# Expert gates by a hyperbolic tangent, an early table load, and a norm that reads PSUM

### What does this kernel compute?

```python
def _L1_ffn_ref(x, Wg, bg, W1, W2):            # 8 experts, 2 chosen, rank 64, SCALING = 2
    logits = xf @ Wg.T + bg
    top_gates, top_idx = jax.lax.top_k(logits, K)
    top_gates = jax.nn.softmax(top_gates, axis=-1)
    h = jax.nn.gelu(jnp.einsum('nd,erd->enr', xf, W1), approximate=False)
    eout = SCALING * jnp.einsum('enr,edr->ned', h, W2)
    sel = jnp.take_along_axis(eout, top_idx[:, :, None], axis=1)
    out = jnp.sum(top_gates[:, :, None] * sel, axis=1)
...
            h = a * jax.nn.gelu(g, approximate=False)      # feed-forward, each of 2 layers
```

### What does the change do?

The gates of the two chosen logits a and b, by softmax 1/(1+exp(b-a)) and so on, become 1 + tanh((2l - (a+b))/2) for the chosen l and 0 for the others, which is twice the softmax, so the factor 2, the sum and its reciprocal go. The tangent is evaluated behind Gelu. Gelu's table set is loaded by hand ahead of the wait for the hidden values, in the experts and in the feed-forward. The last norm reads the product from PSUM; the scaled copy in SBUF is gone.

```diff
+GELU_AND_TANH = "gelu_and_others"
...
-        def dve_close(lane, here):
-            dve_stats(lane, here)
+        def dve_close(lane, here, block):
+            dve_stats(lane, block)
             yield
-            dve_scale(lane, here, here)
+            dve_scale(lane, here, block)
...
+            act.preload_act_table_set(GELU_AND_TANH)
             act.wait_ge(*at("pe.hidden"))
             for c, (lo, n) in enumerate(CHUNKS):
                 mark = act.activation(gate[0:n, c, :], ..., ACT.Gelu,
...
         def act_experts(lane):
-            act.wait_ge(*at("dve.rest"))
-            for i in range(TPS):
-                mark = act.activation(exps[:, i, :, :], three[:, i, :, :], ACT.Exp, bias=negative[:, i:i + 1], scale=1.0)
-            mark.then_inc(*did("act.e"))
+            act.preload_act_table_set(GELU_AND_TANH)
             act.wait_ge(*at("pe.hid"))
             act.activation(hid, both(lane), ACT.Gelu).then_inc(*did("act.hid"))
+            act.wait_ge(*at("dve.distance"))
+            act.activation(tangent, distance, ACT.Tanh, scale=0.5).then_inc(*did("act.tangent"))
             act.preload_act_table_set(LOG_AND_EXP)
...
         def dve_experts(lane, here):
-            dve.tensor_scalar(negative, three[:, :, 2, 0], -1.0, None, ALU.mult)
-            dve.memset(three[:, :, 2, 2:EXPERTS], LOWEST).then_inc(*did("dve.two"))
+            dve.tensor_tensor(both_sum, two[:, :, 0], two[:, :, 1], ALU.add)
+            dve.memset(two[:, :, 2:EXPERTS], LOWEST).then_inc(*did("dve.two"))
             dve.wait_ge(*at("dve.two"))
-            for i in range(TPS):
-                mark = dve.match_replace(three[:, i, 1, :], three[:, i, 2, :], three[:, i, 0, :], LOWEST)
+            dve.scalar_tensor_tensor(out=distance, in0=logits, scalar=2.0, in1=bc(both_sum, EXPERTS), op0=ALU.mult,
+                                     op1=ALU.subtract).then_inc(*did("dve.distance"))
+            for i in range(TPS):
+                mark = dve.match_replace(rest[:, i, :], two[:, i, :], logits[:, i, :], LOWEST)
             mark.then_inc(*did("dve.rest"))
+            dve.wait_ge(*at("dve.rest"))
+            dve.tensor_tensor(chosen, logits, rest, ALU.not_equal).then_inc(*did("dve.chosen"))
             yield
             yield
-            dve.wait_ge(*at("act.e"))
-            dve.tensor_tensor(gates, exps[:, :, 0, :], exps[:, :, 1, :], ALU.subtract).then_inc(*did("dve.gates"))
-            dve.tensor_tensor(total, exps[:, :, 2, 0], exps[:, :, 2, 1], ALU.add).then_inc(*did("dve.total"))
+            dve.wait_ge(*at("act.tangent"))
+            dve.wait_ge(*at("dve.chosen"))
+            dve.scalar_tensor_tensor(out=gates, in0=tangent, scalar=1.0, in1=chosen, op0=ALU.add, op1=ALU.mult).then_inc(*did("dve.gates"))
             dve.wait_ge(*at("dve.gates"))
             dve.wait_ge(*at("act.hid"))
             by_e = hid.rearrange("p i (e r) -> p i e r", r=RANK)
             dve.tensor_tensor(by_e, by_e, bc(gates, RANK), ALU.mult).then_inc(*did("dve.weighted"))
-            dve.wait_ge(*at("dve.total"))
-            dve.reciprocal(total, total).then_inc(*did("dve.share"))
...
-            dve.wait_ge(*at("pe.out"))
-            dve.wait_ge(*at("dve.share"))
-            for i in range(TPS):
-                mark = dve.tensor_scalar(here[:, i, :], b0[:, i * P:(i + 1) * P], total[:, i:i + 1], 2.0, ALU.mult, ALU.mult)
-            mark.then_inc(*did("dve.here"))
-            dve.wait_ge(*at("dve.here"))
...
                 yield from dve_experts(lane, here)
-                yield from dve_close(lane, here)
+                dve.wait_ge(*at("pe.out"))
+                yield from dve_close(lane, here, psum[:, 2 * lane, 0:SEQ].rearrange("p (i d) -> p i d", i=TPS))
```

More of the change, by code:

```diff
@@ L1405, in d_views @@
             hid, hid_t = (work[lane][:, n, :].rearrange("p (i c) -> p i c", i=TPS) for n in range(2))
[L1407 to L1410, removed]
+            by_tile = [work[lane][:, 2, 16 * n:16 * n + 16].rearrange("p (i e) -> p i e", i=TPS) for n in range(7)]
+            return hid, hid_t, by_tile, work[lane][:, 2, 128:128 + TPS]
         def pe_experts(lane, here):
@@ L1414, in pe_experts @@
             b0, two, hT = psum[:, 2 * lane, :], both(lane), feats[lane]
-            hid, hid_t, three, exps, gates, by_row = d_views(lane)
+            hid, hid_t, by_tile, both_sum = d_views(lane)
             pe.wait_ge(*at("dve.scaled"))
@@ L1447, in act_experts @@
             did, at = seq.of(lane)
-            hid, hid_t, three, exps, gates, (negative, total) = d_views(lane)
+            hid, hid_t, (logits, rest, two, distance, tangent, chosen, gates), both_sum = d_views(lane)
             act_turn(lane, False)
@@ L1469, in dve_experts @@
             b0 = psum[:, 2 * lane, :]
-            hid, hid_t, three, exps, gates, (negative, total) = d_views(lane)
+            hid, hid_t, (logits, rest, two, distance, tangent, chosen, gates), both_sum = d_views(lane)
             yield
             dve.wait_ge(*at("pe.logits"))
-            dve.tensor_tensor(three[:, :, 0, :], b0[:, 0:TPS * EXPERTS].rearrange("p (i e) -> p i e", i=TPS),
+            dve.tensor_tensor(logits, b0[:, 0:TPS * EXPERTS].rearrange("p (i e) -> p i e", i=TPS),
                               d_bg[:, :].unsqueeze(1).broadcast_to([P, TPS, EXPERTS]), ALU.add).then_inc(*did("dve.logits"))
@@ L1478, in dve_experts @@
             for i in range(TPS):
-                mark = dve.max(three[:, i, 2, :], three[:, i, 0, :])
+                mark = dve.max(two[:, i, :], logits[:, i, :])
             mark.then_inc(*did("dve.greatest"))
             dve.wait_ge(*at("dve.greatest"))
-            dve.tensor_scalar(negative, three[:, :, 2, 0], -1.0, None, ALU.mult)
-            dve.memset(three[:, :, 2, 2:EXPERTS], LOWEST).then_inc(*did("dve.two"))
+            dve.tensor_tensor(both_sum, two[:, :, 0], two[:, :, 1], ALU.add)
+            dve.memset(two[:, :, 2:EXPERTS], LOWEST).then_inc(*did("dve.two"))
             dve.wait_ge(*at("dve.two"))
+            dve.scalar_tensor_tensor(out=distance, in0=logits, scalar=2.0, in1=bc(both_sum, EXPERTS), op0=ALU.mult,
+                                     op1=ALU.subtract).then_inc(*did("dve.distance"))
             for i in range(TPS):
-                mark = dve.match_replace(three[:, i, 1, :], three[:, i, 2, :], three[:, i, 0, :], LOWEST)
+                mark = dve.match_replace(rest[:, i, :], two[:, i, :], logits[:, i, :], LOWEST)
             mark.then_inc(*did("dve.rest"))
+            dve.wait_ge(*at("dve.rest"))
+            dve.tensor_tensor(chosen, logits, rest, ALU.not_equal).then_inc(*did("dve.chosen"))
             yield
             yield
-            dve.wait_ge(*at("act.e"))
-            dve.tensor_tensor(gates, exps[:, :, 0, :], exps[:, :, 1, :], ALU.subtract).then_inc(*did("dve.gates"))
-            dve.tensor_tensor(total, exps[:, :, 2, 0], exps[:, :, 2, 1], ALU.add).then_inc(*did("dve.total"))
+            dve.wait_ge(*at("act.tangent"))
+            dve.wait_ge(*at("dve.chosen"))
+            dve.scalar_tensor_tensor(out=gates, in0=tangent, scalar=1.0, in1=chosen, op0=ALU.add, op1=ALU.mult).then_inc(*did("dve.gates"))
             dve.wait_ge(*at("dve.gates"))
@@ L1566, in dve_sequences @@
                 dve.wait_ge(*at("dve.here"))
-                yield from dve_close(lane, here)
+                yield from dve_close(lane, here, here)
                 yield from dve_open(lane, x, here)
```

### What did one profiled run look like?

How to read it: one execution, slowest core, us unless ns; L and a number is a source line. 1 busy time by engine, 2 the same in 40 slices (tenths; PEclk the granted TensorE clock), 3 DMA queues, 4 the chain that set the end, 5 groups by cost and what they waited for, 6 DMA issues and landing times.

```text
span 3029.8 us, 57255 instructions
## 1 busy us (share of the span) xinstructions
PE 2685.1 (89%) x21315; PEld 2159.4 (71%) x21315; DVE 1995.9 (66%) x6285; ACT 1943.2 (64%) x4614; POOL 1263.4 (42%) x1316
## 2 busy tenths in 40 slices
PE   5998999999999999998889877998879988699886
PEld 3667888888888888887667655776547775477754
DVE  5886767777777777777666557565565655666554
ACT  4764554555555555545678777786767868688684
POOL 2433444444444444445754108551065710558100
PEclk9999999999999999999899988998989989899997
DMA  5551010110110010100000000000000000000000
GB/s 171 189 204 43 29 36 28 34 32 29 33 32 29 29 36 29 32 26 1 1 1 1 1 3 6 1 1 1 3 6 1 1 1 1 6 3 1 1 1 7
DMA packets 72006, 82.86 MB, mean 27 GB/s; under 512 B 6832, under 2 KB 54064, under 8 KB 71728
## 3 DMA queue, kind: packets, MB, share of 16 engines
q1 hardware_dynamic: 71728, 79.20, 7.9%
HBM read 43.52 MB, written 35.65 MB: 26 GB/s over the span
## 4 chain that ended last, share of the span: by engine, by line
PE 61%; ACT 16%; DVE 11%; issue 3%; POOL 2%; POOLq 0%; DVEq 0%
PE psum L519 10%; PE psum L524 10%; PE psum L907 4%; PE psum L961 3%; ACT work L1037 3%; PE psum L1300 3%; PE psum L1190 3%; ACT work L1343 2%; PE psum L1309 2%; ACT work L1348 2%; PE psum L491 2%; PE psum L976 2%; PE psum L944 2%; PE psum L499 2%; PE psum L554 2%
## 5 line engine op out<-in xcount | busy, mean ns | idle before, releaser
L772 POOL TENSOR_TENSOR work<-work 128x544 f32<-128x544 f32 (+1 forms) x384 | 444.5, 1161 | 611.2 <-DVE work L687 566.5
L519 PE MATMUL psum<-work 128*128 128x136 f32 x3072 | 421.9, 282 | 23.5 <-DVE work L693 22.7
L524 PE MATMUL psum<-work 128*128 128x136 f32 x3072 | 431.8, 285 | 7.8 <-DVE work L687 7.6
L524 PEld LDWEIGHTS psum<-work 128*128 128x128 f32 x3072 | 380.9, 190 | 53.1 <-issue 38.5
L519 PEld LDWEIGHTS psum<-work 128*128 128x128 f32 x3072 | 381.6, 190 | 41.6 <-DVE work L693 30.9
L618 ACT ACTIVATE work<-work 128x544 f32<-128x544 f32 (+1 forms) x320 | 184.8, 589 | 331.0 <-DVE work L693 331.0
L687 DVE SCALAR_TENSOR_TENSOR work<-work,psum 128x544 f32<-128x544 f32 x384 | 275.8, 718 | 105.6 <-PE psum L519 103.8
L693 DVE SCALAR_TENSOR_TENSOR work<-psum,work 128x544 f32<-128x544 f32 x320 | 229.9, 722 | 129.9 <-PE psum L524 91.8
L1037 ACT ACTIVATE work<-work,small 128x128 f32<-128x128 f32 (+1 forms) x512 | 222.2, 511 | 31.1 <-DVE small L1090 30.9
L877 DVE CUSTOM_DVE_ANT_0 work<-psum,c_bias 128x128 f32<-128x128 f32 (+1 forms) x512 | 151.9, 354 | 133.8 <-PE psum L1300 133.7
L961 PE MATMUL psum<-values,work 128*128 128x65 f32 x1024 | 166.7, 288 | 51.8 <-ACT work L1042 51.1
(11 more groups left out here) (247 smaller groups left out, 6144.1 us busy)
## 6 DMA issues: line engine op xcount, KB each, us to landing
k_turn<-gram SPq DMA_DIRECT2D x64, 256.0 KB, 2.8
k_turn<-kern SPq DMA_DIRECT2D x64, 256.0 KB, 2.8
kern<-work SPq DMA_DIRECT2D x32, 256.0 KB, 2.5
gram<-work SPq DMA_DIRECT2D x32, 256.0 KB, 2.8
kern<-q_turn SPq DMA_DIRECT2D x32, 256.0 KB, 2.4
gram<-k_turn SPq DMA_DIRECT2D x32, 256.0 KB, 2.8
stream<-in_x SPq DMA_DIRECT2D x4, 512.0 KB, 6.2
x<-in_x SPq DMA_DIRECT2D x16, 128.0 KB, 2.4
```

The source lines that it names most:

```text
L519: mm = pe.matmul(out_of(j), st[:, j, 0:P], st[:, j, :], start=True, stop=True)
L524: mm = pe.matmul(out_of(j), diff[:, j, 0:P], diff[:, j, :], start=True, stop=True)
L772: pool.tensor_tensor(lin[:, :, columns], part[:, :, columns], diff[:, :, columns], ALU.subtract).then_inc(*did("pool.lin"))
```

### What were the times without the change?

| | before |
|---|---|
| median of 3 runs | 3040.04 us (3032.59 to 3048.59) |
| the profiled execution: time, span | 3031.08 us, 3029.8 us |
| TensorE matmul, busy | 2685.1 us, 89% |
| VectorE, busy | 1995.9 us, 66% |
| ScalarE, busy | 1943.2 us, 64% |
| GpSimd, busy | 1263.4 us, 42% |
| granted TensorE clock, mean | 0.953 of full speed |

### What was expected?

A dependent chain of one sequence bounds the end; before that four sequences share in-order queues, TensorE 89% busy. Gains of 2.0 us (last stage), 3 us (others) and nothing (feed-forward) take 5 off 3040: 3035 us, 8 in 10 between 3020 and 3047.

### Faster or slower?

Change in run time: +0.27%.

| | before | after |
|---|---|---|
| median of 20 runs each | 3039.22 us (3022.56 to 3055.51) | 3048.03 us (3039.09 to 3062.37) |
| the profiled execution: time, span | 3031.08 us, 3029.8 us | 3045.88 us, 3044.6 us |
| ScalarE, VectorE busy | 1943.2, 1995.9 us | 1939.2, 1986.9 us |
| TensorE matmul, busy | 2685.1 us | 2702.8 us |
| granted TensorE clock, mean | 0.953 | 0.947 |

After to before is 1.0027, 95% interval 1.0014 to 1.0039: slower by 8.2 us (4.3 to 11.9; the two medians are 8.8 us apart), with less work on ScalarE and VectorE, the same matmuls on TensorE, and a lower mean clock for them.

The account below looks back on a forecast made before the run.

Parts of the forecast that it names:

- The last stage gives about 2.0 us: Last experts stage: Gelu some 2.0 us earlier, net about 1.4 after tangent and gate product; scalings leaving save 0.61 us.
- In the feed-forward the moved load is worth nothing: 32 feed-forward stages: ScalarE idled only 0.6 us in all before the loads, so moving them gains nothing.
- In the other stages some 0.2 us is gained in each, 3 us in all, since ScalarE is late: Other experts stages: early load hides nothing, exponentials' saving returns behind Gelu; scaling's removal, mostly off the path, leaves 0.2 us each.
- The strongest slower way: All 16 experts stages: tangent and gate product hold up VectorE's queue behind Gelu, about 0.9 us each, nothing back: 3054 us.
- The gain was weighed against the spread of the times before: Whole kernel: the summed gain of 5 us off 3040 is less than the earlier times' spread, 3032.6 to 3048.6 us.

### Why was the prediction wrong?

It said 3035 us, 3020 to 3047, by a gain of 5 us; measured were 3048.03 us against 3039.22, by the ratio of 1.0027 a loss of 8.2 us.

The main cause is TensorE's clock. A round is the time from the experts stage of one sequence to that of the next in its lane; there are three of them, and each takes 396 us instead of 392.5. The added 3.4 us lie almost wholly in two stretches of local attention, far from the changed lines, in which the same matmuls run at a granted clock of 0.90 instead of 0.95 and 1.00 (34.64 us for 32.91, and 33.66 for 30.36). The last stretch of the round gives 1.90 us back, and the one with the changed experts stages takes 0.27 us more. Three rounds cost 10.4 us, the end of the kernel gives back 2.4 us, and what is left, 8.0 us in the profiles from the first Gelu of an experts stage to the end (1251.4 us for 1243.4), agrees with the measured 8.2 us. Two things show that the clock does it, and not the time of the new instructions. The kernel before with two fills of 0.27 us in each experts stage, and nothing of the change in it, had its experts stretch grow by 0.14 us and its rounds by 3.4 us to 396, with the same stretches of local attention at 0.90, and its median lost 9.5 us (ratio 1.0046, 1.0025 to 1.0067). And in ten profiled executions of eight kernels the second of these stretches took 30.4 us at 1.00 wherever the rounds were of 392.5 us, and 33.7 us at 0.90 wherever they were of 396.

- **The last stage gives about 2.0 us.** Right: it went from 16.11 to 13.69 us, 2.4 us less, of which about 0.2 are a different clock in it. The load is finished before the hidden values come, Gelu starts 2.02 us behind the start of the product that makes them instead of 4.00, and the scaling is gone. The tangent was cheaper than thought, 0.21 us for 0.30.
- **In the feed-forward the moved load is worth nothing.** Right: the load's idle time is 0.6 us in all in both kernels; it had already gone ahead of the wait for the hidden values.
- **In the other stages some 0.2 us is gained in each, 3 us in all, since ScalarE is late.** This step failed, twice. First, it priced ScalarE's queue and left out VectorE's: two new operations of 0.17 us stand there ahead of the next lane's norm, which ScalarE's copy and then TensorE wait for, and TensorE's pause grew from 1.41 to 1.72 us. Second, and this decided, it added such tenths up as if the clock were fixed: in place of a gain of 3 us the three rounds lost 10.4. The tenths do not add up. The two operations put into the kernel before alone gave the same pause of 1.71 us and no longer round (392.5 us, ratio 1.0006, 0.9983 to 1.0028). In the changed kernel, putting the choice (the removal of the two greatest logits and the comparison that marks them) behind the next lane's norm made the pause 1.23 us, brought rounds of 392.5 us back, took 12.3 us off what follows the first Gelu and gave a ratio of 0.9988 (0.9969 to 1.0008). That pause is shorter than before the change, and the round still is not: tenths saved in a stage bought nothing there either.
- **The strongest slower way was the tangent and gate product holding VectorE up behind Gelu, 3054 us.** The sign came out, not the mechanism. With the tangent moved ahead of Gelu the loss stayed (1.0022, 1.0002 to 1.0041), and with the tangent left behind Gelu but the choice moved it went.
- **The gain was weighed against the spread of the times before, 3032.6 to 3048.6 us.** As far as two executions of the kernel before can tell, that spread comes from the part ahead of the experts stages: they reached the first experts Gelu at 1786.40 and 1809.93 us and took 1243.4 and 1243.3 us from there on.

The norm that reads PSUM is no part of the loss: alone it gave a ratio of 0.9981 (0.9965 to 0.9998) with rounds of 392.5 us, and the change without it was as slow as with it (1.0028, 1.0009 to 1.0046).

Open is what exactly tips a round. In the changed kernel it went with the choice ahead of the norm; the distance and the comparison put there in the kernel before were not enough; which of the other differences, the early table loads among them, adds the rest was not isolated. That the clock's falls come at moments of their own, which a shift of the round meets or misses, is argued and not shown. The Trainium skill, "TensorE: Matmul & The Clock Gate", section "What's actually happening", says that the clock follows how busy the engine has lately been, and that the watch on it runs freely and does not start anew with a kernel. The traces fit this in so far as the same matmuls behind the same pause of 1.33 us met either clock (30.36 us at 1.00, 33.66 us at 0.90); that the watch runs freely is shown by no run here.

### What carries over to other kernels?

Where TensorE's granted clock moves between its two levels, cut both traces at the same matmuls and read the clock of each stretch before looking for a cause in the changed lines: here 0.14 us more in one stretch made a round 3.4 us longer, and 2.25 us more in the same stretch of another kernel made it no longer. In queues woven from several lanes, ask of each added instruction whose next instruction stands behind it: with the choice behind the next lane's norm TensorE's pause was 1.23 us, with it ahead 1.72. Compare the parts of executions in which executions of one kernel agree: here two profiles of each kernel separated 8 us in this way, where whole spans of one kernel differed by 23.

### What was not expected of the hardware?

- Ten profiled executions of eight kernels have 30 rounds, all of them either 392.4 to 392.8 or 395.9 to 396.3 us and none between, although in the kernels cut into stretches the one with the experts stages takes from 102.0 us (before) to 104.7 us (the changed kernel with the choice moved). The third round is closer still: 392.52 to 392.54 us in five executions and 395.92 to 395.95 us in the other five. The two executions of before that began the rounds 23.5 us apart had them equal within 0.1 us.
- A small operation of VectorE can take far longer than its shortest time: the sum of two logits (128x2) took from 0.16 to 0.98 us in the changed kernel, 0.59 on average, and in the last stage it took 0.65 us and ended when GpSimd's addition of 0.73 us, begun just ahead of it, ended (3030.39 and 3030.37 us). That the one waits for the other is not tested.
